# Eight matmuls on zeros at the head of a two-block attention and FFN kernel, and a first attention with one-bank reductions and reordered slots

## The diff under test

- `gwide`, a tile that is filled much later, is cleared first on GpSimd, and eight float32 matmuls of 128x128 by 128x512 on its zeros stand in TensorE's list: three before `k0`, two between `xt0` and `q0`, two before the first `t0`, one after it. They write a PSUM bank that nobody reads.
- GpSimd's memset of the value tile (128x4096) waits for the first normalisation.
- `a0` takes any two neighbouring banks of the ring, with no alignment, and VectorE reduces each bank by itself: 64 reductions of 512 columns for 32 of 1024. The next unit of the first bank waits for the first of the two only.
- `xt0` of batches 2 and 3 and `xt1` of batch 1 move one slot ahead; `g1` of batches 1 and 2 move one slot back, or behind the loop.

```diff
+    def two(kind, key, readers, banks):
+        at = ring[0] % len(banks)
+        units.append((kind, key, (banks[at], banks[(at + 1) % len(banks)]), readers))
+        ring[0] += 2
+    def warm(n):
+        for _ in range(n):
+            units.append(("warm", (count_warm[0],), (everything[ring[0] % 8],), "-"))
+            count_warm[0] += 1
+        ring[0] += 1
...
+    warm(3)
     for i in range(2):
         small("k0", (0, i), "a", everything)
     small("xt0", (0,), "a", everything)
+    warm(2)
     for i in range(2):
         small("q0", (0, i), "v", everything)
-    double("a0", (0, 0), "v", everything)
+    two("a0", (0, 0), "v", everything)
...
     small("q0", (1, 0), "a", everything)
+    warm(2)
     small("t0", (0, 0), "v", everything)
+    warm(1)
...
-        (0, 2): [("k0", (2, 0), "a"), ("v0", (1,), "v"), ("norm", (0, 3), "")],
-        (0, 3): [("xt0", (2,), "a"), ("q0", (2, 0), "a"), ("t0", (1, 2), "v")],
+        (0, 2): [("k0", (2, 0), "a"), ("v0", (1,), "v"), ("xt0", (2,), "a"), ("norm", (0, 3), "")],
+        (0, 3): [("q0", (2, 0), "a"), ("t0", (1, 2), "v")],
...
-        (1, 2): [("k0", (3, 0), "a"), ("v1", (5, 0), "v"), ("norm", (1, 0), "")],
-        (1, 3): [("xt0", (3,), "a"), ("q0", (3, 0), "a"), ("xt1", (0,), "a"), ("t0", (2, 2), "v")],
+        (1, 2): [("k0", (3, 0), "a"), ("v1", (5, 0), "v"), ("xt0", (3,), "a"), ("norm", (1, 0), "")],
+        (1, 3): [("q0", (3, 0), "a"), ("xt1", (0,), "a"), ("t0", (2, 2), "v")],
...
-        (2, 3): [("xt1", (1,), "a"), ("v1", (7, 1), "v"), ("g1", (1,), "a"), ("t0", (3, 2), "v")],
-        (3, 0): [("k1", (0, 0), "a"), ("v1", (0, 0), "v")],
+        (2, 3): [("v1", (7, 1), "v"), ("xt1", (1,), "a"), ("t0", (3, 2), "v")],
+        (3, 0): [("g1", (1,), "a"), ("k1", (0, 0), "a"), ("v1", (0, 0), "v")],
...
-        (3, 3): [("xt1", (2,), "a"), ("k1", (0, 3), "a"), ("v1", (1, 1), "v"), ("g1", (2,), "a")],
+        (3, 3): [("xt1", (2,), "a"), ("k1", (0, 3), "a"), ("v1", (1, 1), "v")],
...
+    small("g1", (B - 2,), "a", wide)
     small("v1", (2, 0), "v", wide)
...
+            def warm(o, n):
+                if n == 0:
+                    pe.wait_ge(sem("warm_cleared"), 1)
+                return matmul(bank(o), gwide[:, 0, :], gwide[:, :, :].rearrange("p b n -> p (b n)"))
...
+            nc.gpsimd.memset(gwide[:, :, :].rearrange("p b n -> p (b n)"), 0.0).then_inc(sem("warm_cleared"), 1)
...
             pool.wait_ge(sem("rstd_ready"), 1)
+            pool.wait_ge(sem("xn_ready"), 1)
             nc.gpsimd.memset(v0[:, :, :, :].rearrange("p t h e -> p (t h e)"), 1.0).then_inc(sem("v0_ones"), 1)
...
-                    signal(nc.vector.tensor_reduce(
-                        nm0[:, nm_buffer(b, 1 if b == 0 and u >= 4 else 0), :, at:at + ROWS0 + 1:ROWS0].rearrange("p t j -> p j t"),
-                        psum[:, o:o + 2, :].rearrange("p j (t s) -> p j t s", t=TB), AX.X, ALU.max, negate=True), kind)
+                    for j in range(2):
+                        row_ = at + ROWS0 * j
+                        signal(nc.vector.tensor_reduce(
+                            nm0[:, nm_buffer(b, 1 if b == 0 and u >= 4 else 0), :, row_:row_ + 1],
+                            bank(index["a0", (b, u)][1][j]).rearrange("p (t s) -> p t s", t=TB).unsqueeze(2), AX.X,
+                            ALU.max, negate=True), kind)
```

More of the change, by code:

```diff
@@ L87, in double @@
         ring[0] += 2
+    def two(kind, key, readers, banks):
+        at = ring[0] % len(banks)
+        units.append((kind, key, (banks[at], banks[(at + 1) % len(banks)]), readers))
+        ring[0] += 2
     def step(kind, key, engines="v"):
         units.append((kind, key, (), engines))
+    def warm(n):
[3 more added lines that the diff above has]
+        ring[0] += 1
+    count_warm = [0]
     def place(todo, banks):
@@ L111, in schedule @@
     small("xt0", (0,), "a", everything)
+    warm(2)
     for i in range(2):
         small("q0", (0, i), "v", everything)
-    double("a0", (0, 0), "v", everything)
+    two("a0", (0, 0), "v", everything)
     step("norm", (0, 1))
     for u in range(1, 3):
-        double("a0", (0, u), "v", everything)
+        two("a0", (0, u), "v", everything)
     small("k0", (1, 0), "a", everything)
     small("xt0", (1,), "a", everything)
-    double("a0", (0, 3), "v", everything)
+    two("a0", (0, 3), "v", everything)
     small("q0", (1, 0), "a", everything)
+    warm(2)
     small("t0", (0, 0), "v", everything)
+    warm(1)
     def scores(b, g):
@@ L153, in schedule @@
         for key in due[:-1]:
-            double("a0", key, "v", narrow0)
+            two("a0", key, "v", narrow0)
         scores(b, g)
         for key in due[-1:]:
-            double("a0", key, "v", narrow0)
+            two("a0", key, "v", narrow0)
         place(dense[b, g], narrow0)
@@ L316, in xattn_ffn_kernel @@
         before.append([last_of_bank.get(k) for k in banks])
+        if kind == "warm":
+            for k in banks:
+                last_of_bank[k] = None
+            continue
+        reads = len(banks) if kind == "a0" else 1
         for who in readers or "v":
-            read_count[kind, who] = read_count.get((kind, who), 0) + 1
+            read_count[kind, who] = read_count.get((kind, who), 0) + reads
             when_read[kind, key, who] = read_count[kind, who]
-        for k in banks:
-            last_of_bank[k] = [(f"{kind}_read_{who}", read_count[kind, who]) for who in readers or "v"]
+        for i, k in enumerate(banks):
+            later = reads - 1 - i if reads > 1 else 0
+            last_of_bank[k] = [(f"{kind}_read_{who}", read_count[kind, who] - later) for who in readers or "v"]
     with ExitStack() as ctx:
@@ L567, in a0 @@
                         g, rows_ = row_group(u, j)
-                        mm = matmul(bank(o + j, slice(qt * S, (qt + 1) * S)),
+                        mm = matmul(bank(index["a0", (b, u)][1][j], slice(qt * S, (qt + 1) * S)),
                                     tops(q0_sb[rows_, b, g, qt * P:(qt + 1) * P]), tops(k0_sb[rows_, b, g, :]))
@@ L572, in t0 @@
             def t0(o, b, part):
-                pe.wait_ge(sem("a0_read_v"), 8 * b + (8 if part else 4))
+                pe.wait_ge(sem("a0_read_v"), 16 * b + (16 if part else 8))
                 for qt in range(TB):
@@ L787, in _ @@
             emit = {
-                "k0": k0, "v0": v0_, "q0": q0, "a0": a0, "t0": t0, "s0": s0, "o0": o0, "d0": d0, "w0": w0,
+                "warm": warm, "k0": k0, "v0": v0_, "q0": q0, "a0": a0, "t0": t0, "s0": s0, "o0": o0, "d0": d0, "w0": w0,
                 "v1": v1_, "k1": k1, "g1": g1, "gc": gc, "mb": mb, "u1": u1, "y1": y1, "q1": q1, "qk": qk, "a1": a1, "t1": t1,
```

## What the kernel has to compute

```python
q = query @ Wq.T + bq; k = key @ Wk.T + bk; v = value @ Wv.T + bv      # 16 heads of 8
scores = jnp.einsum('bhqd,bhkd->bhqk', q, k) / jnp.sqrt(jnp.float32(D_K))
stable = scores - jnp.max(scores, axis=-1, keepdims=True)
e = jnp.exp(stable)
attn = e / jnp.sum(e, axis=-1, keepdims=True)
ctx = jnp.einsum('bhqk,bhkd->bhqd', attn, v)
...
x = x + _L0_xattn_ref(_layernorm(x, axis=-1), ctx_1024, ctx_1024, ...)
```

## Where the time went without the edit

| | |
|---|---|
| time, median of 3 (lowest, highest) | 408.55 us (404.74, 410.23) |
| time of the profiled execution, its span | 405.28 us, 403.5 us |
| PE, DVE, ACT busy over the span | 84%, 58%, 42% |
| 12 to 20 us: PE, DVE busy, granted clock | 5.28, 6.64 of 8 us, 0.98 |
| 20 to 30 us: PE, DVE busy, granted clock | 8.84, 7.89 of 10 us, 0.67 |
| 30 to 40 us: PE, DVE busy, granted clock | 9.04, 8.55 of 10 us, 1.00 |
| 40 to 100 us: PE, DVE busy, granted clock | 52.03, 38.46 of 60 us, 0.91 |
| 100 to 140 us: PE, DVE busy, granted clock | 35.65, 18.30 of 40 us, 1.00 |
| chain that ended last, by engine | PE 62%, DVE 25% |
| DVE, 128x512 float32 from PSUM (L1259) | 690 ns each |

### One profiled run, no edit

How to read it: one execution, slowest core, us unless ns; L and a number is a source line. 1 busy time by engine, 2 the same in 40 slices (tenths; PEclk the granted TensorE clock), 3 DMA queues, 4 the chain that set the end, 5 groups by cost and what they waited for, 6 DMA issues and landing times.

```text
span 403.5 us, 7191 instructions
## 1 busy us (share of the span) xinstructions
PE 340.3 (84%) x2740; PEld 221.6 (55%) x2740; DVE 235.6 (58%) x427; ACT 168.9 (42%) x279; POOL 140.3 (35%) x162
## 2 busy tenths in 40 slices
PE   4788888899988987787999899989999997985564
PEld 3465544455547874463666566655667553663543
DVE  5788675665444366967444344243442299798645
ACT  3235535535742437414556456525553442321001
POOL 6501000010101004100755556817575755623052
PEclk9969988989999999969999999999999997999675
DMA  5990000002010000010000050000400040000000
GB/s 176 415 397 4 2 2 2 0 2 54 16 38 2 0 2 2 2 36 18 0 2 2 1 108 2 2 2 3 106 2 1 3 107 1 8 7 14 15 0 13
DMA packets 7952, 15.79 MB, mean 39 GB/s; under 512 B 1648, under 2 KB 5872, under 8 KB 6896
## 3 DMA queue, kind: packets, MB, share of 16 engines
q1 hardware_dynamic: 7920, 15.34, 11.9%
HBM read 14.71 MB, written 0.57 MB: 38 GB/s over the span
## 4 chain that ended last, share of the span: by engine, by line
PE 62%; DVE 25%; issue 6%; POOL 3%; ACT 2%; DMA 1%; POOLq 0%; DVEq 0%; ACTq 0%
PE psum L519 60%; DVE nm L1222 4%; DVE neg_max L1308 3%; DVE rden L1333 3%; DVE xn L1101 2%; DVE rden L1242 1%; POOL rstd L979 1%; ACT r_p L853 1%; DVE stats L1089 1%; PE psum L541 1%; PE psum L771 1%; DVE r_q L1114 1%; POOL late_sb L1050 1%; POOL late_sb L1051 1%; DVE r_q L1128 1%
## 5 line engine op out<-in xcount | busy, mean ns | idle before, releaser
L1308 DVE TENSOR_REDUCE neg_max<-psum 128x2 f32<-128x768 f32 x64 | 60.3, 957 | 56.1 <-PE psum L519 56.1
L921 ACT ACTIVATE r_p<-psum 128x1536 f32<-128x1536 f32 x32 | 46.5, 1453 | 60.2 <-PE psum L519 60.2
L1050 POOL TENSOR_TENSOR late_sb<-r_p 128x512 f32<-128x512 f32 x32 | 41.4, 1294 | 56.2 <-ACT r_p L921 56.0
L519 PE MATMUL psum<-r_p,r_v 128*32 128x256 f32 (+1 forms) x512 | 52.2, 399 | 5.0 <-DVE r_ko L1334 5.0
L978 POOL TENSOR_SCALAR veps<-mv 128x2 f32<-128x2 f32 x16 | 4.8, 302 | 146.9 <-DVE mv L1092 146.7
L519 PE MATMUL psum<-r_q,r_ko 64*128 64x256 f32 x384 | 47.6, 381 | 0.0
L1051 POOL TENSOR_TENSOR late_sb<-late_sb,r_p 128x512 f32<-128x512 f32 x32 | 40.7, 1271 | 2.5
L1222 DVE TENSOR_REDUCE nm<-psum 128x4 f32<-128x1024 f32 x32 | 38.0, 1221 | 5.4 <-PE psum L519 5.0
L853 ACT ACTIVATE r_p<-psum 128x1024 f32<-128x1024 f32 x32 | 31.1, 1023 | 20.0 <-PE psum L519 20.0
L519 PEld LDWEIGHTS psum<-r_p,r_v 128*32 128x32 f32 (+1 forms) x512 | 23.0, 126 | 29.9 <-issue 14.5
L519 PEld LDWEIGHTS psum<-r_q,r_ko 64*128 64x128 f32 x384 | 35.0, 191 | 7.0 <-issue 0.3
(11 more groups left out here) (135 smaller groups left out, 565.8 us busy)
## 6 DMA issues: line engine op xcount, KB each, us to landing
r_q<-in_tw SPq DMA_DIRECT2D x4, 1024.0 KB, 15.9
r_q<-inverse_rows SPq DMA_DIRECT2D x6, 512.0 KB, 5.7
late_sb<-in_late SPq DMA_DIRECT2D x1, 1484.0 KB, 10.1
r_ko<-in_mem_k SPq DMA_DIRECT2D x4, 256.0 KB, 3.8
rows_sb<-in_rows SPq DMA_DIRECT2D x1, 836.0 KB, 7.0
r_w<-in_wv SPq DMA_DIRECT2D x1, 512.0 KB, 10.9
r_w<-in_wk SPq DMA_DIRECT2D x1, 512.0 KB, 15.6
r_w<-in_wq SPq DMA_DIRECT2D x1, 512.0 KB, 19.6
```

The costliest lines, as they stand in the source:

```text
L519: return nc.tensor.matmul(o, w, m, start=start, stop=stop, skip_group_check=True)
L921: nc.scalar.activation(p1[:, at:at + 2].rearrange("p n k s -> p n (k s)"), scores1, ACT.Exp, scale=float(DK1) ** -0.5).then_inc(sem("s1_re ...
L1050: then(nc.gpsimd.tensor_tensor(to, p1[:, n:n + 2, 0, :], p1[:, n:n + 2, 1, :], ALU.add))
L1308: signal(nc.vector.tensor_reduce(neg_max1[:, b % 2, qt, :, c], psum[:, o:o + 2, 0:keys], AX.X, ALU.max, negate=True), kind)
```

## Measured

Run time went down by 3.8%.

The changed kernel took 392.06 us (median of four; 390.17 to 393.17), the kernel before 407.42 us: ratio 0.9617, interval 0.9538 to 0.9697. That is faster by 15.4 us where 6 were forecast, and outside the range. (Ratios here leave disturbed runs out, so they can differ a little from the quotient of two medians.) The spans of the profiled executions are 403.5 and 390.5 us.

The account below looks back on a forecast made before the run. A chain was taken to bound the first 14 us, VectorE was fuller to 40, TensorE to 120. Terms -2, -1, -3, +2, -1.5 sum to -5.5 us, from 408.55 to 403, shaded to 402.5; range 396.5 to 407.5.

Parts of the forecast that it names:

- Head: First 14 us: with TensorE busy beforehand the keys' and queries' projections save 2.6 us, zero matmuls overrun by 0.6; net -2 us.
- Slots: Transposes' copies behind exponentials, five TensorE waits totalling 4.2 us: moved a slot ahead, copies are done in time; -3 us.
- Single banks: Row-maxima reductions split by bank: +2 us for costlier reductions, -1.5 us for earlier banks and no skipped ones.
- the dearer reductions: Two 512-column reductions cost 1380 ns for 1221, 5 us over 32 units; counts where VectorE binds, to 40 us: +2 us.
- banks that come free earlier: Earlier and unskipped banks return part of TensorE's 2.6 us wait for reductions, and some more in the ring: -1.5 us.
- The clock: TensorE at half clock from about 21 to 27 us: a fuller start may return some 3 us, weighted to -1 us.
- the two zero matmuls before the queries: Before the queries' projection: estimated at 1.1 us from 0.28 us per 256 columns, overrunning ScalarE's copy by 0.6 us.
- The held-back memset: First normalisation, 3.68 us beside GpSimd's memset: ends near 5.8 us without it, leaving the keys' projection, ended at 8.2, the limit.

## Afterwards

### Why the prediction was wrong

The sum was a third of what came. The main cause of the measured 15.4 us lies from 50 to 116 us, in batches 1 to 3 of the first attention, where TensorE is the limit. There two parts of the change each took away waits of TensorE, and with the waits three stretches at half its clock: 9.8 us of the 13.0 by which the traced spans differ. One part, "single banks", is the row maxima reduced one PSUM bank at a time. The other, "new slots", is the transposes of batches 2 and 3 placed earlier and two gate units placed later. "Head" is the zero matmuls and the held-back memset. This table is the stretch from the first to the last reciprocal of row sums, in ten traces of nine kernels:

| | stretch, us | PE busy, us | PE idle, us | granted clock |
|---|---|---|---|---|
| kernel before | 65.95 | 58.92 | 7.03 | 0.92 |
| new slots (alone; with zero matmuls) | 61.13; 61.16 | 56.99; 57.07 | 4.14; 4.09 | 0.94 |
| single banks (alone; with zero matmuls) | 60.89; 60.89 | 55.28; 55.29 | 5.61; 5.60 | 0.97 |
| one reduction per bank, pairs aligned | 61.17 | 55.35 | 5.82 | 0.97 |
| slots and single banks (four traces) | 56.16 to 56.20 | 53.33 to 53.36 | 2.83 | 1.00 |

Slots give 4.8 us, single banks 5.1, both 9.8: in this stretch they add up. Of the 9.8 us, 4.2 are idle time and 5.6 matmuls that ran at full clock.

The half clock followed the waits. Near 54 and 82 us it came in all three traces with reductions over two banks and in none of the seven with single banks. Near 68 us it came in all four with the old slots and in none of the six with the new ones.

The whole kernel with single banks and new slots alone took 392.32 us, with the head as well 391.74, on the same chip, where the kernel before took 405.41.

- **Single banks: the step that failed.** The prediction charged 2 us for the dearer reductions, gave 1.5 us back for banks that come free earlier, and so put them at half a microsecond of loss. They gained 5.1 us in this stretch: 1.4 of idle time and 3.6 of clock. With them alone the kernel took 397.73 us, for 405.26 on that chip. Three things were missed. Two reductions were priced at the sum of their times, 1380 ns for 1221; in the traces they overlap, four of one bank took 2.50 us for 2.44, and all of them together cost 1.6 us more (39.6 us busy for 38.0), not 5. VectorE wasn't the limit there: it was 38.8 of 65.95 us busy, and the second reduction runs while TensorE already fills the first bank. With one reduction per bank as the only change, pairs still aligned, 4.8 of the 5.1 us came. And the wait for a reduction that shrank from 0.73 to 0.15 us was the second of two close together; with the first still there, at 1.07 us, the clock stayed full.
- **The clock: looked for in the wrong place.** The prediction priced only one half-clock stretch, that at the head, "about 21 to 27 us" (the windows of 1 us put it at 19.7 to 26.5). The kernel before had a granted clock of 0.91 from 40 to 100 us, and the prediction didn't ask what that was: three stretches of some 3.4 us at 1.2 GHz for 2.4, near 54, 68 and 82 us, each behind TensorE's longest idle times. At a mean of 0.92 the clock is half for 0.08 x 2 x 65.95 = 10.6 us, which costs an estimated 5.3; the busy time fell by 5.6. The Trainium skill, "TensorE: Matmul & The Clock Gate", in "HAM oscillation — how this bites in real kernels", prices throttled time at one half of its duration; this trace agrees, with 5.6 us for 10.6.
- **Slots: right in mechanism, short in size.** 3 us were forecast, for copies that stood behind an exponential and held TensorE up in five waits of 4.2 us together. In this stretch idle time fell by 2.9 us. But the wait of 1.51 us at 65 us was followed by half clock, and its end gave 1.9 us more. Of the five waits only two, 0.87 and 1.51 us, went because a transpose moved ahead. Two, 0.65 and 0.72 us, went because the gate unit that reads the copy moved back, and the fifth, 0.47 us at the head, is not touched by the slots.
- **Head: too much expected.** 2 us for the projections and 1 for the clock were forecast; the head is worth 0.6 us on the same chip, which can't be told from nothing. The estimate for the two zero matmuls before the queries, 1.1 us, was too small by 0.8: a float32 matmul is listed twice in the trace, and they took 1.88. The three at the start held the keys' projection up from 4.45 to 6.58 us, so that it ended at 8.5 for 8.2 although it ran in 1.94 us for 3.76. And where the clock is half while the later ones run, the two in a row take 3.15 us. The first maxima then came at 20.76 us, for 19.57 before, 17.35 in the trace without the zero matmuls alone, and 19.98 in that with nothing of the head. The half clock of the head, some 6.8 us long in the kernel before, was 3.4 us in one trace of the changed kernel and absent in the other.
- **The held-back memset: right, and worth little.** The normalisation took 0.60 us for 3.68, but the projection of the keys was the limit behind it, as forecast. That the two block each other fits the Trainium skill, "SBUF — State Buffer", "Who interferes with whom": where an operation of VectorE takes the pair of ports that it shares with GpSimd, whoever issues first holds the pair for its whole instruction and the other waits. The trace agrees that VectorE waited: the pair took 3.68 us beside a memset of 3.51. It doesn't show who was first, as their recorded starts are 4.80 and 4.82 us.

Two limits of this account. First, the waits alone don't decide about the clock. Behind the last row sums TensorE waits 1.9 us for a normalisation in all ten traces. Half clock followed about 1 us later in four of them and not in the other six, among these both of the changed kernel. Why is open.

Second, only the stretch adds up, not the whole times. Beside the kernel before on their chips, slots alone measured 9.7 us less, single banks alone 7.5, and both without the head 13.1. Outside the stretch the span is 337.6 us in the kernel before, 334.3 and 335.0 in two traces of the changed kernel, and 331.0 to 338.7 in the others. So the remaining 3.2 of the 13.0 us of span, 1.9 before the first row sums and 1.3 behind the last, isn't put down to a part of the change. The first row sums came between 45.3 and 50.0 us over all traces, and 1.7 us apart (48.03 and 46.29) in two of the changed kernel itself.

### What to carry to other kernels

Before pricing a wait of TensorE, look at the clock behind it. A wait of 0.7 us that follows another of 1 us went here with 3.4 us at half clock, an estimated 1.7 us more in matmuls, so removing a wait may pay off twice. Cutting a two-bank read into two one-bank reads cost its engine little (0.05 us on 1.22 here) and gave the first bank free after 0.68 us; it paid here, where TensorE waited for the bank and the reading engine had room. Don't add up the times of short instructions on one engine without a look at whether their records overlap. Dummy matmuls at the head weren't worth their place here: they raised the rate of the next projections and spent the gain themselves.

### What the runs showed of the hardware

Matmuls on zeros raise TensorE's rate: behind three of them the keys' projection took 1.94 us for 3.76. They also run at half rate themselves when the clock falls, 3.15 us for 1.88.

The granted clock of the profile doesn't show the slow start. In the kernel before it reads 1.00 from 5 to 13 us, while the projections of keys and queries took 3.76 and 3.56 us, for 1.94 and 1.89 in the changed kernel.

The state of the clock in the first 30 us differs between runs of the same instructions. With the head of the kernel before, the queries' projection took 3.56 us in one trace, 3.78 in another and 1.99 in three, and the half clock near 20 us came in four of these five. From the first to the last row sums it did not vary: kernels with the same slots and banks agreed within 0.04 us, on several chips. Behind that it varied again. A wait of 1.92 us was followed by half clock in four traces of ten.
